# Eight matrix products on a cleared tile ahead of the first real product

## What was changed

A new semaphore `idle_set` is added. VectorE clears the first of eight slices of `junk` ahead of its first split and raises the semaphore. TensorE waits for it and then multiplies the cleared slice with itself eight times (bf16, 128x128 by 128x512) into PSUM bank 7, which nobody reads before a real product starts anew in it.

```diff
+        idle_set = sem("idle_set")
...
+            nc.vector.memset(junk[:, 0, :], 0.0).then_inc(idle_set, 1)
             for k in range(KD):
                 dve.wait_ge(in_hi, 2 * k + 1)
                 low(wd_lo[:, k, 0:D], wd[:, k, 0:D], wd_hi[:, k, 0:D]).then_inc(in_lo, 1)
...
+            pe.wait_ge(idle_set, 1)
+            for i in range(8):
+                mm(ps[:, 7, :], junk[:, 0, 0:P], junk[:, 0, :], start=True, stop=True)
             for i, (arrived, n) in enumerate(((in_hi, 2), (in_lo, 1), (in_lo, 2))):
                 pe.wait_ge(arrived, n)
                 for b in range(HB):
```

## What the kernel has to compute

```python
x = _layernorm(x + _L0_attn_ref(x, wq_down, wq_up, ...))   # latent attention, 16 heads
x = _layernorm(x + _L0_xattn_ref(x, ctx_512, Wq, Wkv_expand, Wout))
x = _layernorm(x + _L0_ffn_ref(x, ...))                    # 16 experts, 2 taken; 2 shared

# the start of _L0_attn_ref
q_c = _rms_norm(x @ wq_down.T, q_norm_w)      # 512 -> 384
kv_c = _rms_norm(x @ wkv_down.T, kv_norm_w)   # 512 -> 128
k_rope_shared = (x @ wk_rope.T)
```

## The kernel as it stood

| what | value |
|---|---|
| median of three runs | 839.01 us |
| the profiled execution's own time | 837.5 us |
| its span | 835.7 us |
| TensorE busy with matmuls | 816.4 us (98%), 4270 of them |
| VectorE busy | 530.9 us (64%) |
| ScalarE busy | 456.7 us (55%) |
| TensorE's share of the chain that ended last | 89% |

### One profiled run, no edit

How to read it: one execution, slowest core, us unless ns; L and a number is a source line. 1 busy time by engine, 2 the same in 40 slices (tenths; PEclk the granted TensorE clock), 3 DMA queues, 4 the chain that set the end, 5 groups by cost and what they waited for, 6 DMA issues and landing times.

```text
span 835.7 us, 13323 instructions
## 1 busy us (share of the span) xinstructions
PE 816.4 (98%) x4270; PEld 698.3 (84%) x4270; DVE 530.9 (64%) x994; ACT 456.7 (55%) x1189; POOL 241.1 (29%) x284
## 2 busy tenths in 40 slices
PE   7999999999999999999999999999999999999997
PEld 5887888888888888888867788888889888888885
DVE  4657746854854777778797566355655656656466
ACT  6427445643743666887786524254746737557050
POOL 0142311231132141655562005312332332320520
PEclk9999999999999999999999999999999999999999
DMA  9113413241260343312220306444555645634522
GB/s 347 66 45 114 179 56 85 92 168 41 72 230 17 83 163 93 88 41 58 56 74 1 101 3 226 150 125 140 190 181 173 227 140 176 211 131 139 141 73 89
DMA packets 42749, 99.99 MB, mean 120 GB/s; under 512 B 16016, under 2 KB 24080, under 8 KB 41584
## 3 DMA queue, kind: packets, MB, share of 16 engines
q1 hardware_dynamic: 31648, 61.62, 23.1%
q0 software_dynamic: 11056, 37.79, 13.9%
HBM read 71.59 MB, written 20.97 MB: 111 GB/s over the span
## 4 chain that ended last, share of the span: by engine, by line
PE 89%; DVE 4%; ACT 3%; issue 1%; DMA 1%; SPq 1%; DVEq 0%; ACTq 0%
PE ps L1553 71%; PE ps L1716 4%; PE ps L1900 2%; PE ps L1574 2%; PE ps L1613 2%; PE ps L1890 2%; PE ps L1724 1%; PE ps L1784 1%; ACT Pt L890 1%; DMA kb<-kx 1%; PE ps L1902 1%; SPq L589 1%; DVE stats L1173 1%; PE ps L1568 1%; PE ps L1605 0%
## 5 line engine op out<-in xcount | busy, mean ns | idle before, releaser
L645 POOL TENSOR_TENSOR Pt<-Pt,rowinv 112x448 f32<-112x448 f32 x64 | 59.6, 936 | 169.2 <-DVE rowinv L1157 169.0
L890 ACT ACTIVATE Pt<-ps,negmax 112x112 f32<-112x112 f32 x256 | 87.2, 358 | 26.9 <-DVE negmax L1150 26.4
L1553 PE MATMUL ps<-x2T_hi,ws_hi 128*128 128x448 f32 x256 | 95.3, 372 | 1.6 <-DVE x2T_lo L1094 1.6
L1553 PE MATMUL ps<-x2T_hi,ws_lo 128*128 128x448 f32 x256 | 93.6, 366 | 0.0
L1553 PE MATMUL ps<-x2T_lo,ws_hi 128*128 128x448 f32 x256 | 93.6, 365 | 0.0
L1553 PE MATMUL ps<-w_hi,h_hi 128*128 128x512 f32 x224 | 89.9, 401 | 0.0
L1021 ACT ACTIVATE hf<-ps,b 128x448 f32<-128x448 f32 x64 | 40.6, 634 | 88.0 <-PE ps L1553 87.3
L1553 PE MATMUL ps<-w_hi,h_lo 128*128 128x512 f32 x224 | 88.5, 395 | 0.0
L1553 PE MATMUL ps<-w_lo,h_hi 128*128 128x512 f32 x224 | 88.4, 395 | 0.0
L1094 DVE TENSOR_TENSOR h_lo<-hf,h_hi 128x448 fp32r<-128x448 f32 x64 | 39.9, 623 | 45.8 <-ACT h_hi L1022 45.6
L1439 DVE TENSOR_TENSOR acc<-ps,acc 128x512 f32<-128x512 f32 x56 | 38.6, 689 | 45.0 <-PE ps L1553 45.0
(11 more groups left out here) (289 smaller groups left out, 2212.3 us busy)
## 6 DMA issues: line engine op xcount, KB each, us to landing
stage<-in_wf SPq DMA_DIRECT2D x30, 513.0 KB, 4.2
rows_in<-in_zeros SPq DMA_DIRECT2D x30, 256.0 KB, 5.5
xs<-rows_in POOLq DMA_DIRECT2D x29, 256.0 KB, 4.3
rows_out<-yb POOLq DMA_DIRECT2D x29, 256.0 KB, 2.7
stage<-in_wb SPq DMA_DIRECT2D x4, 1280.0 KB, 5.7
stage<-in_wa SPq DMA_DIRECT2D x8, 512.0 KB, 4.4
qr<-ro_hi SPq DMA_DIRECT2D x64, 56.0 KB, 1.9
qr<-ro_lo SPq DMA_DIRECT2D x64, 56.0 KB, 1.9
```

Source lines behind the costliest of these rows:

```text
L645: nc.gpsimd.tensor_tensor(p, p, rowinv[0:S, b % 2, :].unsqueeze(2).broadcast_to([S, GH, S]), ALU.mult).then_inc(norm_done, 1)
L890: last = nc.scalar.activation(Pt[0:S, b % 2, h * S:(h + 1) * S], ps[0:S, b % 2, h * S:(h + 1) * S], ACT.Exp, bias=negmax[0:S, b % 2, h:h + 1],
L1553: ins = mm(dst, w, x, start=start and i == 0, stop=stop and i == len(ops) - 1, skip_group_check=not (start and stop))
```

## Measured

Change in run time: -0.14%.

| | before | after |
|---|---|---|
| median of 22 runs | 838.67 us | 837.22 us |
| lowest to highest | 837.03 to 840.03 | 836.39 to 838.71 |
| profiled execution: time / span | 837.5 / 835.7 us | 837.22 / 835.3 us |
| TensorE busy, matmuls | 816.4 us, 4270 | 817.7 us, 4278 |

The ratio is 0.9986, 95% interval [0.9979, 0.9992]: 0.14% less, or 1.2 us of 838.67, with an interval of 0.7 to 1.8 us. The medians lie 1.45 us apart. The single pair of profiled executions shows only 0.4 us in the span, so it does not stand for the whole effect; the runs of either kernel spread over 2.3 to 3.0 us.

A forecast was written before the change was run, and what follows sets the result against it. TensorE was taken to bound the kernel from 4.82 us on. A 1.6 us clock gain, less a 0.2 us later start, gave 1.4 us, of which 1.3 was kept: 839.01 - 1.3 = 837.7 us, range 836.5 to 839.2.

The forecast's parts named there:

- Eight real products gain 1.6 us.: At the kernel's start, eight real products run at the upper clock level, 0.23 instead of 0.435 us each, gaining 1.6 us.
- The first real product starts 0.2 us late.: At the start, extra products run from near 1.5 to near 5.0 us, so the first real product starts 0.2 us late.
- Little takes that back.: After the first products, later inputs and few idle stretches cost little: 1.3 of the 1.4 us lead is kept.
- The other side that was named: At the start, the clock rises near 8.3 us regardless; extra products delay the first real one by 0.5 us: 839.5 us.

## Afterwards

### Why the prediction was right, and where it was not

The cause of the gain is that TensorE has already worked without a break when its first real products come, so that it leaves the lower clock level earlier among them. With the eight extra products cut from 512 columns to 16, and everything else kept, the kernel took 838.89 us, against 837.22 with the full ones (837.54 when these were run again beside it) and 838.67 before the change. With only the clearing and the wait kept it took 838.81 us. Of the twelve first real products 7 to 12 ran at the lower level in four traces without full-size extra work, and 1 to 4 in three with it.

**The forecast as a whole** was 837.7 us, a gain of 1.3 us or 0.15%, most likely under 0.2%. Measured were 837.22 us and 0.14% [0.08%, 0.21%]. The direction and size held; 0.34 of the 0.5 us between the two times is only that the kernel before took 838.67 us in the 22 runs compared and not 839.01. But the gain was put together otherwise: the clock's part of it was counted too large, and a stretch that the forecast did not have made up for that, whether by the change's doing or by luck.

**"Eight real products gain 1.6 us."** This is the term that was mis-sized: it measured 0.67 us in the first pair of traces and 1.2 us in the means. The forecast read in the one trace of before that the first eight products came 0.41 to 0.46 us apart and the rest 0.23, and supposed that the rise would come as long after the first work as there, which would leave none of the eight at the lower level. The rise does not keep to such a delay. Four traces without full-size work ahead (two of the kernel before, one with only the clearing and the wait, one with 16 columns) have about 7 to 8, 9, 7 and 12 real products at the lower level; three traces of the changed kernel have 4, 3 and 1. Each costs 0.195 us more there. In means, the eleven products behind the first take (3.81 + 4.05 + 3.73 + 4.69) / 4 = 4.07 us without the extra work and (3.14 + 2.90 + 2.55) / 3 = 2.86 us with it: 1.2 us gained. It comes as near to 1.6 as that because the kernel before is on average worse off than in the trace that was read, while the changed one keeps a few at the lower level. The 4.69 us are from the slowest of eleven runs; without that trace the gain is 1.0 us.

The Trainium skill, page "TensorE: Matmul & The Clock Gate", section "The HAM clock gate", says that the same kernel shows a different number of cold matmuls, those at the lower level, from run to run. These traces agree, with 7 to 8 and 9 in two executions of the same kernel before and 4, 3 and 1 in three of the changed one. The same section gives 426.7 ns from start to start at 512 columns for the lower level and 215.7 ns for the upper; here the weight loads of the extra products come 426 ns apart, and the real products at the upper level 230 ns, 14 ns above the page's figure.

**"The first real product starts 0.2 us late."** The number held, though not by its working. The first real product is done at 5.87 us in all three traces of the changed kernel and at 5.64 in the mean of the four others: 0.23 us late. The extra products began at 1.85 us rather than 1.5 and the last was done at 5.44 rather than 5.0, which alone would have made it later; but in the kernel before the first product takes 0.77 us on the idle engine, and in the changed one it is done 0.43 us after the last extra product, as the two overlap. VectorE could clear the tile only at 1.52 us, because seven semaphore increments stand ahead of it in its list, about 0.09 us each, the last at 1.33. With the clearing ahead of them the extra products might start some 0.6 us earlier, which would be enough to take the 0.23 us away; that is an estimate, no run has it. The net lead at the start is 1.2 - 0.2 = 1.0 us, not 1.4 (0.8 without the trace of the slowest run).

**"Little takes that back."** This held. The mean lead of the changed kernel's three traces over the four others is 0.97 us in slice 1 (8.82 against 9.79) and 1.02 us at 428 us (427.53 against 428.55): 98% busy, TensorE passes a lead at its first products on through 420 us.

**What the forecast did not have** is the stretch from there to the feed-forward part, in which the clock falls again in most traces, and with a different cost. It took 18.4 to 19.9 us in these traces: 19.07 us in the mean without extra work, 18.75 with it. That brings the mean lead from 1.02 to 1.34 us, near the measured 1.2 to 1.45. Whether the earlier start has a hand in these 0.3 us, or three and four traces are simply too few, stays open. The clocks of all runs do not speak for the first: the mean granted clock is 0.9972 over 35 runs of the kernel before and 0.9968 over 34 of the changed one, so the changed kernel is not less at the lower level.

**The other side that was named**, that the clock rises near 8.3 us whatever ran before, did not happen: in the changed kernel's three traces the spacing falls to the upper one by 6.95 us at the latest.

**The number of extra products.** With sixteen the twelve real ones all ran at the upper level, but the first was done at 8.44 us instead of 5.87, and the kernel took 838.18 us, ratio 1.0003 [0.9993, 1.0014]: no gain over before can be seen. The second eight had no idle time left to fill. They delayed the first real product by 2.57 us, and brought the others only the 0.3 us that three traces with eight still lose to the lower level (2.86 against 2.55 us).

### What to carry to other kernels

If TensorE sits idle for some microseconds before its first products and bounds the kernel afterwards, full-size products on a cleared tile in that idle time can be worth the trouble: here the earlier rise of the clock gave 1.0 to 1.2 us, the later first real product cost 0.2, and 0.8 to 1.0 us of 838 was left at the start. Eight products of 16 columns, 0.38 us of work in all, did nothing. A difference of 0.15% cannot be sized from one trace of each kernel, as the moment of the clock's rise moved the end of the first stage by 0.5 us among three traces of the same kernel, and a fall of the clock halfway cost between 0 and 1.5 us: compare medians of many runs, and take from traces only where the lead is born and whether it survives. Measure a push-back between like points, end to end or start to start: from the end of the last extra product it seemed to be 0.6 us, and it is 0.2.

### What the runs showed of the hardware that was not expected

The granted clock does not show the lower level at the start. In the kernel with 16 columns all twelve products from 4.85 to 10.11 us ran at 0.43 to 0.46 us each, and the windows view still reads 1.00, as it did for the first four products of the kernel before (window, length, busy, matmuls, granted clock, DMA share, GB/s):

```profile
4.85:10.11 5.26, 5.26 (x12) 1.00 0.97 335
```

Later in the kernel it does show it. Between cross-attention and the feed-forward part TensorE has several waits of 0.5 us and more, and the granted clock falls below 1.00 in seven of the eight traces. The same window in the changed kernel's first trace and in the kernel with 16 columns:

```profile
440.00:450.00 10.00, 7.62 (x42) 1.00 0.00 0
```

```profile
440.00:450.00 10.00, 8.06 (x31) 0.66 0.00 0
```

In the first the granted clock stays at 1.00, in the second it is 0.66, and the timeline of the kernel with 16 columns shows what it hits:

```profile
437.43 0.45 PE L1555 MATMUL ps<-PT_hi,vN_hi 112*128 112x448 f32 x1 [0.55 <-DVE PT_lo L1095]
...
439.10 0.47 PE L1555 MATMUL ps<-wx_hi,zx_hi 128*128 128x512 f32 x1 [0.81 <-issue]
...
440.74 0.71 PE L1555 MATMUL ps<-PT_hi,vN_hi 112*128 112x448 f32 x1 [0.70 <-DVE PT_lo L1095]
...
441.99 3.74 PE L1645 MATMUL ps<-ident,acc 128*128 128x128 f32 x16
445.39 0.77 PE L1555 MATMUL ps<-wx_hi,zx_hi 128*128 128x512 f32 x1
445.96 0.63 PE L1555 MATMUL ps<-wx_lo,zx_hi 128*128 128x512 f32 x1
446.39 0.63 PE L1555 MATMUL ps<-wx_hi,zx_lo 128*128 128x512 f32 x1
```

Before this stretch the engine had been idle for 0.55 us and 0.70 us, waiting for VectorE, and in between for 0.81 us, for which the profile names no releaser; then products of 512 columns stand 0.43 to 0.57 us apart instead of 0.23, and sixteen transposes take 3.74 us. These waits alone do not decide it: the changed kernel's first trace has 0.55, 0.83 and 0.70 us at the same places, and its clock does not fall. What does is not shown.

What a fall costs depends on where it lands. In the first trace of the kernel before the granted clock is 0.57 from 438 to 442 us, and still the stretch from 428 us to the feed-forward part takes 18.38 us, no longer than in the changed kernel's trace without a fall. From 436 to 447 us the chain that ended last runs through VectorE alone in both, and TensorE's idle time ahead of the last attention products is 0.17 us in the kernel before, where the changed one has 0.70: the idle time takes up what TensorE loses. In the kernel with 16 columns the fall lands on the sixteen transposes, the chain goes through TensorE from 440.74 us on, and the stretch takes 19.87 us. So the two places at which the clock changes account for 1.35 us (9.08 against 10.43) and 1.49 us of the 2.9 us between the spans of these two traces (835.3 and 838.2).

A cleared tile counts as work for the clock: eight bf16 products of zeros brought the rise forward, to 1 to 4 real products at the lower level from 7 to 12. Whether products of other values do so sooner was not run.
